# Attention and expert layer on one core: a PSUM bank set for the small products, expert rows added to the output by the scatter, places worked out on GpSimd

## What was changed

Three PSUM banks serve the exponentials, three the maxima, and one all small products, which then follow each other through this bank with a count of their own. The ranks are copied out by ScalarE, and for the first six batches GpSimd works out the places that VectorE worked out before. The order in which batches 5 and 6 are sent to the experts' places is moved forward by the table `pieces`. The attention's output is stored to `out` during the attention; the experts' scatters add to it in the DMA, and an expert's scatters wait until those of the expert before it have landed. The zeroed planes, their reload, the final sums and the final stores are gone. Hunks that only rename a count or a bank are left out.

```diff
--- before.py
+++ after.py
@@ -46,7 +46,7 @@
 SLOTS = 8
 UNITS = HG * TT
 PAIRS = HG * TT // 2
-ACT_BANKS, BANK_ACC, DVE_BANKS = 3, 3, 4
+ACT_BANKS, BANK_ACC, DVE_BANKS, BANK_LIGHT = 3, 3, 3, 7
 
 
 
...
@@ -54,17 +54,17 @@
     (0, 0, "qv", "act", 1, 1), (0, 2, "logit", "dve", -2, 0), (0, 4, "avT", "dve", 0, 0), (0, 6, "oT", "act", -1, 0),
     (1, 0, "out", "dve", -1, 0), (1, 2, "zT", "act", 2, 0), (1, 4, "avT", "dve", 0, 0), (1, 6, "qv", "act", 2, 0),
     (2, 0, "yT", "act", -1, 0), (2, 2, "hid", "act", -1, 0), (2, 4, "avT", "dve", 0, 0), (2, 6, "hid", "act", -1, 1),
-    (3, 0, "hid", "act", -1, 2), (3, 2, "hid", "act", -1, 3), (3, 4, "avT", "dve", 0, 0), (3, 4, "rank", "dve", -2, 0),
-    (3, 6, "logT", "act", -1, 0),
+    (3, 0, "hid", "act", -1, 2), (3, 2, "hid", "act", -1, 3), (3, 4, "avT", "dve", 0, 0), (3, 6, "logT", "act", -1, 0),
+    (3, 7, "rank", "act", -2, 0),
 ]
 
 SMALL_APART = [
-    (1, 6, "rank", "dve", -2, 0), (3, 4, "zT", "act", 2, 0), (3, 6, "qv", "act", 2, 0),
+    (1, 6, "rank", "dve", -2, 0), (3, 4, "rank", "dve", -2, 0), (3, 4, "zT", "act", 2, 0), (3, 6, "qv", "act", 2, 0),
 ]
 
 ROUTE = {(0, 3): (2, 3), (0, 5): (4, 5), (0, 6): (6,), (0, 7): (7,),
          (2, 0): (8,), (2, 1): (9,), (2, 2): (10,), (2, 3): (11,), (2, 5): (12,), (2, 6): (13,),
-         (3, 0): (14,), (3, 1): (15,), (3, 5): (17, 18), (3, 6): (19, 20), (3, 7): (21,)}
+         (3, 0): (14,), (3, 1): (15,), (3, 2): (16,), (3, 5): (17, 18), (3, 6): (19, 20), (3, 7): (21,)}
 ROUTE_APART = {(0, 3): (2, 3), (0, 5): (4, 5, 6, 7), (0, 6): (8, 9, 10), (0, 7): (11, 12, 13),
                (1, 5): (14, 15), (1, 7): (17, 18, 19, 20, 21)}
 E_GAP, E_GAP_APART = (2, 4), (1, 1)
@@ -83,7 +83,18 @@
 
 def apart(name, i, part):
 
-    return (name, i) == ("rank", NB - 2) or name in ("zT", "qv") and part == 0 and i in (0, 1)
+    return name == "rank" and i in (NB - 2, NB - 1) or name in ("zT", "qv") and part == 0 and i in (0, 1)
+
+
+def pieces(b, g):
+
+    if b == NB:
+        table = {0: [(3, range(0, 5))], 1: [(3, range(5, 8))]}
+    elif b == NB + 1:
+        table = {0: [(3, range(0, 8))]}
+    else:
+        table = {1: [(3, range(0, 2))], 2: [(3, range(2, 5))], 3: [(3, range(5, 8))]}
+    return [(behind, rows) for behind, rows in table.get(g, []) if b - behind >= 0]
 
 
 def small_uses(G, j):
@@ -96,7 +107,8 @@
             if live(i, NG if name == "avT" else NB) and not apart(name, i, part):
                 uses.append((name, reader, i, part))
     for at_g, at_j, name, reader, ahead, part in SMALL_APART:
-        if (at_g, at_j) == (g, j) and apart(name, b + ahead, part):
+        last_but_one = (name, at_g) == ("rank", 1)
+        if (at_g, at_j) == (g, j) and apart(name, b + ahead, part) and (name != "rank" or last_but_one == (b == NB)):
             uses.append((name, reader, b + ahead, part))
     return uses
...
             for name, reader, i, part in small_uses(G, j):
-                mine = act if reader == "act" else dve
-                mine[name, i, part] = len(mine)
-    return act, dve
-
-
-ACT_TURN, DVE_TURN = turns()
+                light[name, i, part] = len(light)
+    return act, dve, light
+
+
+ACT_TURN, DVE_TURN, LIGHT_TURN = turns()
...
-    y_d = nc.dram_tensor("expert_rows", (2 * NTOK, C), F32).ap()
     x_in = x.rearrange("b (p t) c -> b p t c", t=TT)
     rec_v = rec_d.rearrange("(e p n) r -> e p n r", p=P, n=TT)
-    y_v = y_d.rearrange("(k b p t) c -> b p k t c", k=2, p=P, t=TT)
     out_v = out.rearrange("b (p t) c -> b p t c", t=TT)
+    out_rows = out.rearrange("b t c -> (b t) c")
...
+        light = ps[:, BANK_LIGHT, :]
+
+        def light_bank(name, i, part):
+
+            return ps[:, BANK_LIGHT - part, :] if (name, i) == ("hid", NB - 1) else light
...
+                sp.dma_start(rec_d.rearrange("(p e n) r -> p e n r", p=P, n=TT)[:, 2 * n:2 * n + 2, :, :],
+                             blank[:, :, :, :].broadcast_to([P, 2, TT, REC])).then_inc(rec_blank, 16)
+
+            def sums(b):
+
+                sp.wait_ge(light_read, light_turn("out", b))
+                sp.dma_start(out_v[b], x2_all[:, b, :, :]).then_inc(sum_out, 16)
...
-                if live(G, NE // 2 + NB):
+                if live(G, NE // 2):
                     blanks(G)
-                if live(G - NE // 2 - NB, 2):
-                    r = G - NE // 2 - NB
+                if G % GB == 1 and live(G // GB - 1, NB):
+                    sums(G // GB - 1)
+                if live(G - NE // 2, 2):
+                    r = G - NE // 2
...
-            for k in range(2):
-                for r in range(2):
-                    sp.wait_ge(y_out[r], 16 * TT * (NE // 2 - (r if k == 0 else 0)))
-                for c in range(NB):
-                    sp.dma_start(f_y[c][:, k, :, :], y_v[c][:, k, :, :]).then_inc(f_in[k][c], 16)
-            sp.wait_ge(done_out, 16 * NB)
+            for r in range(2):
+                sp.wait_ge(y_out[r], 16 * TT * (NE // 2))
+            sp.wait_ge(sum_out, 16 * NB)
...
-            def small(name, reader, i, part):
-                if reader == "act":
-                    need(pe, act_read, act_turn(name, i, part) - ACT_BANKS)
-                    bank = act_bank(name, i, part)
+            def small(name, i, part):
+                bank = light_bank(name, i, part)
+                if (name, i) == ("hid", NB - 1):
+                    pe.wait_ge(dve_read, len(DVE_TURN))
                 else:
-                    need(pe, dve_read, dve_turn(name, i, part) - DVE_BANKS)
-                    bank = dve_bank(name, i, part)
+                    need(pe, light_read, light_turn(name, i, part) - 1)
...
+                elif name == "rank":
+                    dst, src = ranks_s[:, :], src[:, 0:(TT + 1) * NE]
+                    need(act, route_done, i)
...
-
-            for c in range(NB):
-                act.wait_ge(f_done, c + 1)
-                act.dma_start(out_v[c], f_y[c][:, 1, :, :]).then_inc(done_out, 16)
...
-                    step(v.reciprocal(den[:, :], den[:, :]))
+                    need(v, rec_out[i % RECS], 16 * 2 * TT * (i // RECS))
+                    step(v.reciprocal(rec[i % RECS][:, :, 0, C] if by_pool else den[:, :], den[:, :]))
+                elif h == 16 and by_pool:
+                    last()
+                    v.tensor_tensor(rec[i % RECS][:, :, 1, C], e_gap[:, :], rec[i % RECS][:, :, 0, C], ALU.mult)\
+                     .then_inc(gates_done, 1)
                 elif h == 16:
                     last()
+                    v.wait_ge(route_done, i)
                     need(v, rec_out[i % RECS], 16 * 2 * TT * (i // RECS))
                     step(v.tensor_copy(rec[i % RECS][:, :, 0, C], den[:, :]))
                     step(v.tensor_tensor(rec[i % RECS][:, :, 1, C], e_gap[:, :], den[:, :], ALU.mult))
-                    v.wait_ge(dve_full, dve_turn("rank", i))
-                    ranks = dve_bank("rank", i)
+                    v.wait_ge(light_full, light_turn("rank", i))
+                    ranks = light
                     step(v.tensor_tensor(pos[:, :, :], ranks[:, 0:TT * NE].rearrange("p (t e) -> p t e", t=TT),
                                          taken[:, :, :].broadcast_to([P, TT, NE]), ALU.add))
                     last()
                     v.tensor_tensor(taken[:, 0, :], ranks[:, TT * NE:(TT + 1) * NE], taken[:, 0, :], ALU.add)\
-                     .then_inc(dve_read, 1)
+                     .then_inc(light_read, 1)
...
-
-            for c in range(NB):
-                v.wait_ge(f_in[0][c], 16)
-                v.tensor_tensor(f_y[c][:, 0, :, :], x2_all[:, c, :, :], f_y[c][:, 0, :, :], ALU.add).then_inc(f_sum, 1)
-            for c in range(NB):
-                v.wait_ge(f_in[1][c], 16)
-                v.wait_ge(f_sum, c + 1)
-                v.tensor_tensor(f_y[c][:, 1, :, :], f_y[c][:, 0, :, :], f_y[c][:, 1, :, :], ALU.add).then_inc(f_done, 1)
...
 
             def destinations(k):
 
-                pool.wait_ge(mask_done, k + 1)
-                pool.tensor_tensor(later[:, 0, :], pick[:, 0, :, 0], pick[:, 1, :, 0], ALU.subtract)
-                pool.tensor_tensor(later[:, 1, :], pick[:, 1, :, 0], pick[:, 0, :, 0], ALU.subtract)\
+                need(pool, rec_out[k % RECS], 16 * 2 * TT * (k // RECS))
+                pool.tensor_scalar(rec[k % RECS][:, :, :, C + 1].rearrange("p t c -> p c t").bitcast(I32),
+                                   token[:, :, :].broadcast_to([P, 2, TT]), 1.0, 0.0, ALU.mult, ALU.add)\
                     .then_inc(dest_q, 1)
-                pool.wait_ge(dest_q, 4 * k + 1)
-                pool.tensor_scalar(later[:, :, :], later[:, :, :], 0.0, float(NTOK), ALU.is_lt, ALU.mult)\
-                    .then_inc(dest_q, 1)
-                pool.wait_ge(dest_q, 4 * k + 2)
-                pool.tensor_tensor(later[:, :, :], later[:, :, :], token[:, :, :].broadcast_to([P, 2, TT]), ALU.add)\
-                    .then_inc(dest_q, 1)
-                pool.wait_ge(dest_q, 4 * k + 3)
```

(142 more changed lines are left out.)

33 lines of the change are left out of this document (11 added, 22 removed).

## The computation

```python
x = x + attention(layernorm(x))      # 16 heads of 8 channels; softmax over 512 keys; output projection
# then x = x + experts(layernorm(x)), with:
logits = relu(x @ rw1 + rb1) @ rw2 + rb2              # 8 experts, hidden size 512
vals, ids = top_k(logits, 2); probs = softmax(vals)
pos = cumsum(one_hot(ids)) - 1                        # place of each row in its expert
keep = pos < 512                                      # the capacity
disp[ids, pos] += x * keep
eo = relu(disp @ ew1 + eb1) @ ew2 + eb2
y = eo[ids, pos] * (probs * keep)                     # summed over the two experts of a token
```

## The kernel as it stood

| what | us |
| --- | --- |
| median of 3 runs | 560.56 (558.83 to 560.88) |
| the profiled execution's own time | 559.02 |
| its span in the profile | 557.3 |
| PE busy | 483.8 (87%) |
| DVE busy | 424.6 (76%) |
| ACT busy | 350.2 (63%) |
| POOL busy | 312.0 (56%) |

### Profiler output for the unedited kernel

The page is one execution under the profiler, slowest core; times in us unless marked ns, Lnnn a source line. Parts: engine busy times, 40 slices in busy tenths (PEclk is TensorE's granted clock), DMA queues, the critical chain, the costliest instruction groups (busy, mean ns, idle before and its releaser), DMA issues.

```text
span 557.3 us, 9764 instructions
## 1 busy us (share of the span) xinstructions
PE 483.8 (87%) x3039; PEld 171.2 (31%) x3039; DVE 424.6 (76%) x1023; ACT 350.2 (63%) x676; POOL 312.0 (56%) x677
## 2 busy tenths in 40 slices
PE   4699999999999999999999999999997601999920
PEld 2132222223322322332232233222223201677720
DVE  3899999988998999999999999989914330344463
ACT  2028888888788888788888887888795200322200
POOL 5966444645365667758775764873451773245540
PEclk9999999999999999999999999999999755999975
DMA  6346444466464536433342534243110002245258
GB/s 204 59 75 139 127 112 99 101 118 134 105 96 99 125 90 111 80 64 67 63 77 46 96 64 77 37 84 58 21 23 2 4 6 59 55 129 152 73 185 301
DMA packets 127915, 50.39 MB, mean 90 GB/s; under 512 B 105961, under 2 KB 120001, under 8 KB 127864
## 3 DMA queue, kind: packets, MB, share of 16 engines
q1 hardware_dynamic: 123064, 44.82, 37.5%
q0 software_dynamic: 3072, 2.52, 1.5%
q10 hardware_dynamic: 1728, 2.43, 1.2%
HBM read 13.64 MB, written 14.78 MB: 51 GB/s over the span
## 4 chain that ended last, share of the span: by engine, by line
PE 76%; POOL 5%; DMA 5%; issue 4%; DVE 4%; ACT 3%; SPq 2%; POOLq 0%; ACTq 0%; DVEq 0%
PE ps L445 21%; PE ps L424 16%; PE ps L435 12%; PE ps L546 5%; PE ps L560 5%; PE ps L489 5%; PE ps L451 4%; POOL dispatched_rows L1139 3%; PE ps L479 3%; ACT probs L612 2%; PE ps L484 2%; PE ps L493 1%; PE ps L498 1%; DMA probs<-expert_rows 1%; DMA x_all<-in_L_attn_x_dram 1%
## 5 line engine op out<-in xcount | busy, mean ns | idle before, releaser
L873 DVE TENSOR_REDUCE neg_max<-ps 128x1 f32<-128x512 f32 x512 | 323.2, 681 | 24.5 <-PE ps L435 22.3
L612 ACT ACTIVATE probs<-ps 128x512 f32<-128x512 f32 x512 | 276.7, 602 | 51.9 <-PE ps L424 50.9
L445 PE MATMUL ps<-probs,va 128*9 128x512 f32 x1024 | 133.9, 595 | 0.2 <-ACT probs L612 0.2
L435 PE MATMUL ps<-ks,qs 64*128 64x512 bf16 x512 | 127.1, 388 | 0.7 <-DVE neg_max L873 0.4
L424 PE MATMUL ps<-qm,ks 64*128 64x512 bf16 x512 | 119.5, 386 | 3.2 <-ACT probs L612 1.2
L424 PEld LDWEIGHTS ps<-qm,ks 64*128 64x128 bf16 x512 | 31.0, 93 | 172.6 <-ACT probs L612 141.0
L1139 POOL DMA_INDIRECT dispatched_rows<-rec,slot x64 | 64.2, 1003 | 29.1 <-issue 27.4
L1075 POOL TENSOR_SCALAR qa<-neg_max 128x16 bf16<-128x16 f32 x32 | 8.4, 263 | 99.8 <-DVE neg_max L873 99.8
L1180 POOL DMA_INDIRECT expert_rows<-y,meta x32 | 31.4, 982 | 40.5 <-DVE y L938 34.7
L435 PEld LDWEIGHTS ps<-ks,qs 64*128 64x128 bf16 x512 | 34.8, 96 | 22.1 <-DVE neg_max L873 15.8
L489 PE MATMUL ps<-yT,rw_s 128*128 128x512 f32 x64 | 37.2, 673 | 0.8 <-ACT yT L643 0.8
(11 more groups left out here) (140 smaller groups left out, 533.9 us busy)
## 6 DMA issues: line engine op xcount, KB each, us to landing
expert_rows<-blank SPq DMA_DIRECT2D x16, 256.0 KB, 2.9
w<-in_L_ffn_ew_dram SPq DMA_DIRECT2D x16, 256.0 KB, 3.2
probs<-expert_rows SPq DMA_DIRECT2D x16, 256.0 KB, 4.4
dispatched_rows<-blank SPq DMA_DIRECT2D x4, 520.0 KB, 3.1
rec_l<-dispatched_rows SPq DMA_DIRECT2D x8, 260.0 KB, 3.9
x_all<-in_L_attn_x_dram SPq DMA_DIRECT2D x8, 256.0 KB, 4.6
out_dram<-probs ACTq DMA_DIRECT2D x8, 256.0 KB, 4.8
dispatched_rows<-rec,slot POOLq DMA_INDIRECT x64, 2.2
```

Of the source, the lines that this page charges most:

```text
L435: pe.matmul(dve_bank("plain", X, 2 * u + i), qs[X % 2][head, pair, tt * P:(tt + 1) * P], ks[X % 4][head, pair, :], start=True, stop=True). ...
L445: mm = pe.matmul(acc[32 * h:32 * h + D + 1, :], va[G // GB % 3][:, st, HG * (G % GB) + h, :], probs[:, st, h, :], start=(st == 0), stop=(s ...
L612: act.activation(probs[:, st, 2 * pair + i, :], act_bank("exp", G, 2 * j + i), ACT.Exp, scale=SCALE).then_inc(act_read, 1)
L873: v.tensor_reduce(neg_max[X % 2][:, pair, tt, i, :], dve_bank("plain", X, 2 * u + i), AXIS.X, ALU.max, negate=True).then_inc(dve_read, 1)
```

## Timing with the edit

Run time went up by 0.89%.

The kernel after takes 565.55 us (564.78 to 566.98), the kernel before 559.99 us beside it (558.83 to 560.88): a ratio of 1.0089, with a 95% interval of 1.0067 to 1.0111. It is slower by 5.6 us, about 0.9%, which is clear of the spread of the runs. The forecast was 554 us and faster.

The account below looks back on a forecast made before the run. TensorE bounds the attention (3 us lost), then GpSimd's scatters and their landings bound the experts: 479 + 69 = 548, 9.5 us sooner. Less the 3 us, that is 6.5 us saved: 554 us, between 541 and 571.

Parts of the forecast that it names:

- this chain, with its wait: Experts' stage: three issues, one landing, a restart, each expert waiting for the one before; 8.6 us for each of eight experts.
- The step that failed: Experts' scatters, sizes of terms: three issues 3.8 us, a landing with addition 4.5 us, restart about 0.3 us.
- Second failed step: After the attention: three more row scatters sent in GpSimd's idle time; first expert scatter near 479 instead of 482.9, 3.8 us sooner.
- Third: Kernel's end: without reload, sums and store, up to 14.9 us go between the last landing (542.4) and the span's end (557.3).
- Fourth, the attention: Attention: TensorE sets the pace; VectorE's lost bank and small products waiting to be read cost an estimated 3 us.
- the stage that decides: Experts' scatters after the attention: from 479 they take 69 us and end at 548, 9.5 us sooner.
- the mechanism of the wait: Experts' stage: each expert's scatters wait until those of the expert before have landed; 8.6 us for each expert.
- The rival named in the forecast: Experts' stage: adding scatters land in 7 us, 11.1 us per expert, about 574 us in all; slower given 0.30.

## Afterwards

### Why the prediction was wrong

The main cause of the loss: an expert's four adding scatters and the wait for their landing take 9.8 us in a row, more than the 7.4 us in which the experts are worked out, so that GpSimd's scatters instead of TensorE's matmuls set the pace of the experts' stage, and the last scatter goes out 20.6 us later than before. With the wait alone taken away, by sending every second expert's rows to a second tensor, the kernel took 550.5 us instead of 565.6, with the addition alone taken away 549.7.

The prediction had this chain, with its wait, and the sum in its form: three issues, one landing, a restart, 8.6 us for an expert. The step that failed is the size of its terms. It carried the spacing of the plain scatters over (three spacings of 1.27, 3.8 us) and put the price of the addition on the landing (4.5 us instead of a median of 3.4). The runs show the price at the issue: an adding issue takes 1.54 us instead of 0.97, so three spacings are 5.5 us. The landing that the next expert waits for, that of the fourth scatter, took 3.4 us on average and not 4.5, and the restart behind it 0.77 us and not 0.3. Together this makes the measured 9.77 us, 1.2 us more than the 8.6, or an estimated 9 us over eight experts. Measured from the first scatter (483.5) to the last landing (seen by 560.8) they took 77.3 us, where 69 had been forecast.

Whether the landing itself is wholly free of the addition is less clear. Over all scatters the median did not rise (3.4 us before, 3.3 after). For the fourth scatters of the last two steps the chain has 2.69 and 3.21 us with the addition, and 2.08 and 2.22 us in the run with plain writes. Landings are counted from the start of the issue, and the issue alone is 0.57 us longer, which leaves little of this difference.

The packets of GpSimd's queue show the addition too. The profile's third part (queue, packets, MB, share of 16 engines), of the kernel before and of the kernel after:

```profile
q0 software_dynamic: 3072, 2.52, 1.5%
```

```profile
q0 software_dynamic: 6656, 2.53, 3.5%
```

The bytes are the same. Before, 96 indirect DMAs make 3072 packets, 32 each, and with the addition alone taken away the kernel after made 3072 again. So if the 64 that did not change still make 32, the adding ones make (6656 - 2048) / 32 = 144 each. The Trainium skill (Perfetto Trace Analysis, "DMA Instruction — SWDGE (GPSIMD)") says that the recorded end of a DMA issued by GpSimd is the end of writing its descriptors, not of the transfer. The trace agrees: the instruction takes 1.54 us, and its data land 3.3 us after its start. That each packet costs GpSimd time was not tried.

The wait itself can't simply be dropped. The Trainium skill (DMA: Bandwidth & Descriptors, "Rules for kernel authors") says that an addition reads its destination and writes it later, and that another write landing in between is lost; no run here shows that, and the run without the wait sent neighbouring experts to different tensors.

Second failed step: the first expert scatter was to go out 3.8 us sooner, since GpSimd sends three more row scatters in a stretch where it idled. It did send them, but the gain became a new wait of 5.3 us for the last batch's places, and the first expert scatter went out 0.6 us later than before (483.5 against 482.9). That batch's path through the router was the next limit close by: before, its places were done at 452.0 (451.81 + 0.17) and its scatters went out at 456.18. Even right behind the places, by the 1.1 us that the kernel after needs, they could have gone out only about 3 us sooner. After, the places were done at 455.4, 3.4 us later, for three reasons. The batch's statistics were ready 0.8 us later (433.46 against 432.70), as the output projection ahead of them took 2.05 us instead of 1.13 at half the granted clock. GpSimd, busy with the five row scatters, took them up 0.8 us after they were ready, before 0.1. And the single PSUM bank made the batch's transposes wait until the batch before had its ranks read: with these ranks in another bank the places were done 2.0 us sooner (453.4) and the first expert scatter went out 2.4 us sooner.

Third: behind the last scatter the prediction counted one landing. The program then waits for GpSimd's queue to drain as well, until 565.0, 4.2 us after the landings were seen. Before, the drain lay hidden under the reload and the sums (over by 546.4, with the span ending at 557.3), so dropping these won less than the prediction counted: 12.7 us behind the last scatter's issue (20.5 before, 7.8 after).

Fourth, the attention: 3 us of loss were forecast, as VectorE has one bank less and every small product waits until the one before it was read. None came up to the last value matmuls: TensorE was still busy 298.25 of 300 us, and these matmuls started 0.8 us sooner. What the single bank cost, it cost behind them, in the last batch's router, as said above.

What was right: the stage that decides, and the mechanism of the wait. The rival named in the forecast, that the kernel gets slower if an adding scatter takes 7 us to land, has the direction of the outcome and the chain, but it too put the price on the landing and not on the issue.

The steps of the forecast, in the time of the span: it had the first expert scatter at 479, or 482 with the attention's 3 us, and the end at 548, or 551. Measured, the start was 483.5 (+1.5), the eight experts to the last landing took 77.3 us instead of 69 (+8.3), and the drain came on top (+4.2). 551 and these make 565, which is the measured span.

### What to carry to other kernels

When a wait closes a loop that had run ahead freely, add up the whole loop (issues, landing, restart) and hold it against the pace of the work: here two prices, the adding issue and the wait, each left the pace of an expert at 7.4 us alone, and together they cost the kernel 15 us. Take an operation's price from a row of that very form; a DMA that adds had another price at the issuing engine than one that writes, and little at the landing. And when an engine is moved forward, look for the input that it will wait for next, for it caps the gain.

### What was not expected of the hardware

The adding indirect DMA of 128 rows of 512 bytes holds GpSimd 1.54 us, the writing one 0.97 us, each with 0.30 us to the next; the median landing, counted from the issue's start, is 3.3 us in the kernel after and 3.4 us in the kernel before.

At the end of the program GpSimd's sequencer records a drain of 11.0 to 12.7 us in these kernels. It starts 1.5 to 5.2 us ahead of the last scatter's issue, so its length holds some of the last issues; it ended 7.5 us after the start of the last issue in all four kernels with adding scatters, and 9.0 and 9.6 us after it in the two with plain ones. In the kernels that end on a scatter it is what ends the span, 4.2 to 4.3 us after the landings were seen with additions, and 6.6 us after with plain writes (541.9 to 548.5). What it waits for was not tried.
